# Narrow attention layers: half of each score round copied to SBUF by ScalarE, masked keys built before the value copies, keys and values of the bias layer made ahead

### What is the reference?

```python
# raw
q = Q.reshape(B, S, 16, 8).transpose(0, 2, 1, 3)      # k, v from the context likewise
scores = einsum('bhqd,bhkd->bhqk', q, k) * 8 ** -0.5
scores = where(causal, scores, lowest); attn = softmax(scores)
x = x + einsum('bhqk,bhkd->bhqd', attn, v)
# bias
qh, kh, vh = layernorm(x) @ Wq.T + bq, ctx @ Wk.T + bk, ctx @ Wv.T + bv
x = x + softmax(where(causal, qh kh / sqrt(8), -inf)) vh @ Wo.T + bo
```

### Which lines change?

1. **Half of each round to SBUF.** VectorE no longer reduces four banks in one or two instructions. It reduces banks 0 and 1 from PSUM (`n_half`), while ScalarE copies banks 2 and 3 to a double buffer `halves` in SBUF (`copy_half`, `n_copied`), which VectorE then reduces (`n_max`). The next round waits for `n_half` and `n_copied`.
2. **Order of a step.** `turn_queries(n)` and `queries_out(n)` move from the start of the step after to the end of the step that makes the maxima.
3. **Masked keys first.** The value copies leave `own_parts` for `own_values(m)`, behind `key_forms(m)`. The masking multiply of `KMS` gets a second operation, the addition of a zero from a column `zero1`.
4. **Bias layer.** The whole context is loaded into the space of the "rows" layer's weights while ffn1 runs. `ahead_of_all` makes keys (4 products of 128x512) and values (16 of 128x128) of all batches after ffn1's last TensorE work and ahead of the wait for the layer's start; ScalarE moves them to SBUF (8 copies of 128x512). The value bias is added by GpSimd in `own_values`. The context slices, their copies, and the per-batch key and value products are gone.

```diff
             def scores(n, k):
...
-                    if n >= 1:
-                        pe.wait_ge(n_max, 3 * A.g(n - 1) + 3)
-                else:
-                    pe.wait_ge(n_max, 3 * A.g(n) + k)
+                if n + k >= 1:
+                    pe.wait_ge(n_half, 3 * A.g(n) + k)
+                    pe.wait_ge(n_copied, 3 * A.g(n) + k)
...
+            def copy_half(n, k):
+                at = 3 * A.g(n) + k
+                act.wait_ge(n_s, at + 1)
+                if 3 * n + k >= 2:
+                    act.wait_ge(n_max, at - 1)
+                act.activation(halves[:, at % 2, :], psum[:, 2 * GROUP:4 * GROUP], ACT.Copy).then_inc(n_copied, 1)
...
             def maxima(n, k):
-                dve.wait_ge(n_s, 3 * A.g(n) + k + 1)
+                at = 3 * A.g(n) + k
+                dve.wait_ge(n_s, at + 1)
...
+                reduce_half(n, k, 0, psum[:, 0:2 * GROUP]).then_inc(n_half, 1)
+                dve.wait_ge(n_copied, at + 1)
+                reduce_half(n, k, 2, halves[:, at % 2, :]).then_inc(n_max, 1)
...
-                    last = pool.tensor_scalar(KMS[:, s, :], src, slabmask[:, s:s + 1], None, ALU.mult)
+                    last = pool.tensor_scalar(KMS[:, s, :], src, slabmask[:, s:s + 1], zero1[:],
+                                              ALU.mult, ALU.add)
...
+            def own_values(m):
+                if biased_kind:
+                    pool.wait_ge(pre_out, 4 + m // 2 + 1)
+                else:
+                    pool.wait_ge(nat_in, 16 * (m + 1))
                 if m >= 2:
                     pool.wait_ge(n_av, 2 * A.g(m - 2) + 2)
...
+            def ahead_of_all():
+                pe.wait_ge(w_in[layer_of[A.kind]], 16 * 9)
+                pe.wait_ge(ctx_all_in, 16)
+                for n, home in enumerate(AHEAD):
+                    pe.matmul(bank[home][:], WK[:], ctx_all[:, n * GROUP:(n + 1) * GROUP],
+                              start=True, stop=True).then_inc(pre_done, 1)
+                for n, home in enumerate(AHEAD):
+                    pe.wait_ge(pre_out, n + 1)
+                    for t in range(TPG):
+                        last = pe.matmul(bank[home][:, t * P:(t + 1) * P],
+                                         ctx_all[:, (TPG * n + t) * P:(TPG * n + t + 1) * P], WV[:],
+                                         start=True, stop=True)
+                    last.then_inc(pre_done, 1)
```

More of the change, by code:

```diff
@@ L340, in turn_norm, with queries, queries_by_token @@
                 last.then_inc(n_ln, 1)
-            def keys_and_queries(m):
-                pe.wait_ge(ctx_ready, A.ctx + m + 1)
-                pe.matmul(bank[3][:, SEQ:2 * SEQ], WK[:], ctxT[:], start=True, stop=True)
+            def ahead_of_all():
[11 more added lines that the diff above has]
+                    last.then_inc(pre_done, 1)
+            def queries(m):
                 pe.wait_ge(n_xnT, A.g(m) + 1)
                 pe.matmul(bank[3][:, 0:SEQ], WQ[:], XO[:, 0:SEQ], start=True, stop=True).then_inc(n_kq, 1)
[L348 to L351, removed]
+            def queries_by_token(m):
                 for i in range(TPB):
@@ L464, in turn_back @@
                 last.then_inc(n_back, 1)
+            if biased_kind:
+                ahead_of_all()
             if A.stages:
@@ L469, in narrow_tensor @@
                 pe.wait_ge(const_in, 16 * 4)
+            pe.wait_ge(zeros_done, A.zeros)
             if biased_kind:
-                pe.wait_ge(w_in[layer_of[A.kind]], 16 * 9)
-            pe.wait_ge(zeros_done, A.zeros)
+                pe.wait_ge(pre_out, 8)
             turn_norm(0)
             if biased_kind:
-                keys_and_queries(0)
-                values_and_queries(0)
+                queries(0)
+                queries_by_token(0)
             for b in narrow_steps():
                 n, m = b + 1, b + 2
-                if b >= 0:
[L480 to L492, removed]
+                for k in range(3):
+                    if n < BATCH:
+                        scores(n, k)
+                    if b >= 0:
+                        turned_scores(b, k)
+                if b >= 0:
                     weighted(b, 0)
@@ L586, in narrow_scalar @@
                     norm_out(m)
-                    if biased_kind:
-                        keys_and_queries(m)
+                if n < BATCH:
+                    queries_out(n)
+                if biased_kind and m < BATCH:
+                    queries(m)
             if biased_kind:
@@ L680, in narrow_vector @@
             if biased_kind:
-                values_and_queries(0)
+                queries(0)
             for b in narrow_steps():
                 n, m = b + 1, b + 2
-                if m < BATCH:
-                    if b == -1 and not A.stages:
+                if m < BATCH and b == -1:
+                    if not A.stages:
                         dve.wait_ge(x_rest_in, 16)
-                    norm_stats(dve, A, m) if b == -1 else None
+                    norm_stats(dve, A, m)
                 if n < BATCH:
@@ L695, in narrow_vector @@
                     normalise(m)
-                    context(m)
+                    if not biased_kind:
+                        context(m)
                 if n < BATCH:
@@ L1172, in start_vector @@
         def start_vector(dve, A):
-            take_context(dve, A, 0)
+            if A.kind != "bias":
+                take_context(dve, A, 0)
             norm_stats(dve, A, 0)
```

124 lines of the change are left out of this document (73 added, 51 removed).

### What does the profiler show before the change?

One profiled execution on the slowest core, in us unless ns is written; L12 is line 12 of the kernel. 1 busy time (PEld: TensorE's weight loads), 2 busy tenths in 40 slices (PEclk: granted clock), 3 DMA queues, 4 the chain that ended last, 5 costly groups with the idle time before them and its releaser, 6 DMA issues.

```text
span 1726.7 us, 28570 instructions
## 1 busy us (share of the span) xinstructions
PE 1472.2 (85%) x9445; PEld 923.3 (53%) x9457; DVE 1094.5 (63%) x2396; ACT 892.7 (52%) x1947; POOL 705.5 (41%) x1039
## 2 busy tenths in 40 slices
PE   5787689999999577777867887699899999996898
PEld 1444346666666456666744444444466666665343
DVE  4544437777777699999954552533477777776444
ACT  1444346666666377777724444233366666663222
POOL 5443115444444489889843331100154444442000
PEclk9999699999999889999989999699999999998999
DMA  1006100000000000000000000000000000000000
GB/s 59 16 13 221 55 3 4 4 3 3 3 3 4 1 1 1 1 0 0 1 7 7 7 7 2 25 0 0 3 4 4 3 3 3 3 0 1 0 12 12
DMA packets 13669, 21.73 MB, mean 13 GB/s; under 512 B 3200, under 2 KB 10256, under 8 KB 13072
## 3 DMA queue, kind: packets, MB, share of 16 engines
q1 hardware_dynamic: 13584, 20.63, 3.4%
HBM read 19.58 MB, written 1.05 MB: 12 GB/s over the span
## 4 chain that ended last, share of the span: by engine, by line
PE 52%; DVE 25%; ACT 9%; issue 7%; POOL 5%; DVEq 0%; ACTq 0%; DMA 0%; SPq 0%; POOLq 0%
DVE sb_VP L649 6%; ACT sb_both L969 5%; PE bank L909 5%; PE bank L887 5%; PE bank L872 4%; DVE sb_both L1742 4%; PE bank L384 3%; DVE bank L1049 3%; POOL sb_QT L733 3%; PE bank L1781 3%; PE bank L860 3%; PE bank L1961 3%; PE bank L839 3%; DVE sb_wneg L1051 2%; PE bank L390 2%
## 5 line engine op out<-in xcount | busy, mean ns | idle before, releaser
L1117 POOL TENSOR_TENSOR sb_both<-sb_both,sb_winv 128x512 f32<-128x512 f32 x256 | 260.8, 1040 | 362.3 <-DVE sb_winv L1056 362.3
L1669 POOL TENSOR_TENSOR sb_KM<-sb_OT 128x1024 f32<-128x1024 f32 x128 | 240.1, 1912 | 31.4 <-DVE sb_both L1742 27.4
L969 ACT ACTIVATE sb_both<-bank,sb_wneg 128x256 f32<-128x256 f32 x512 | 235.1, 475 | 29.1 <-DVE sb_wneg L1051 28.8
L1573 PE MATMUL bank<-sb_ident,sb_both 128*128 128x128 f32 x1024 | 141.6, 288 | 60.1 <-DVE sb_both L1742 37.7
L649 DVE TENSOR_REDUCE sb_VP<-bank 128x8 f32<-128x2048 f32 (+1 forms) x64 | 111.1, 1758 | 94.8 <-PE bank L390 94.8
L1742 DVE SCALAR_TENSOR_TENSOR sb_both<-sb_KM,sb_best,bank 128x1024 f32<-128x1024 f32 x128 | 158.5, 1274 | 10.2 <-ACT bank L1644 10.2
L1573 PEld LDWEIGHTS bank<-sb_ident,sb_both 128*128 128x128 f32 x1024 | 120.2, 148 | 75.5 <-DVE sb_both L1742 49.2
L1051 DVE TENSOR_REDUCE sb_wneg<-bank 128x4 f32<-128x1024 f32 x128 | 156.8, 1225 | 4.4
L909 PE MATMUL bank<-sb_QT,sb_VP 128*64 128x256 f32 x1024 | 138.8, 392 | 19.0 <-DVE sb_QT L1063 13.3
L872 PE MATMUL bank<-sb_KM 64*128 64x256 f32 x1024 | 145.2, 402 | 4.9 <-ACT sb_both L969 4.9
L1644 ACT ACTIVATE bank<-sb_KM 128x1024 f32<-128x1024 f32 x128 | 129.8, 1024 | 36.0 <-DVE sb_both L1742 32.2
(11 more groups left out here) (257 smaller groups left out, 2760.4 us busy)
## 6 DMA issues: line engine op xcount, KB each, us to landing
sb_ctxT_in<-in_ctxT SPq DMA_DIRECT2D x32, 128.0 KB, 2.3
sb_F<-in_F SPq DMA_DIRECT2D x2, 1024.0 KB
sb_XO<-in_ctx SPq DMA_DIRECT2D x8, 128.0 KB, 2.0
sb_WQ<-in_WQ SPq DMA_DIRECT2D x2, 512.0 KB, 5.8
sb_WK<-in_WK SPq DMA_DIRECT2D x2, 512.0 KB, 6.8
sb_WV<-in_WV SPq DMA_DIRECT2D x2, 512.0 KB, 7.6
sb_WO<-in_WO SPq DMA_DIRECT2D x2, 512.0 KB, 8.5
sb_WKQ<-in_WKQ SPq DMA_DIRECT2D x1, 1024.0 KB, 9.1
```

Of the source, the lines that this page charges most:

```text
L969: last = act.activation(PRW[:, t % 4, h, i, :], s[:, h, i, :], ACT.Exp, bias=wneg[:, t % 4, h, i:i + 1], accum_out=wsum[:, t % 4, h, i:i + 1])
L1117: pool.tensor_tensor(p, p, winv[:, t % 4, :, i:i + 1].broadcast_to([P, 2, SEQ]), ALU.mult).then_inc(w_norm, 1)
L1573: last = pe.matmul(weight_bank(c), gated[:, h % 4, c * P:(c + 1) * P], ident[:], is_transpose=True, start=(h == 0 and c % 4 == 0), stop=(h ...
L1669: pool.tensor_tensor(dst, s[:, h, 0, :].unsqueeze(2).broadcast_to([P, NK, NK]), s[:, h, 1, :].unsqueeze(1).broadcast_to([P, NK, NK]), ALU. ...
```

### How fast was the old version?

| what | value |
|---|---|
| median of 3 runs | 1729.38 us (1728.06 to 1730.84) |
| span of the profiled execution | 1726.7 us, some 2.7 us below the median; no device time of its own is on record for that execution |
| busy: PE, DVE, ACT, POOL | 1472.2 (85%), 1094.5 (63%), 892.7 (52%), 705.5 us (41%) |
| raw layer | from the start to about 191 us |
| bias layer | about 880 to 1079 us |

### What happened to the run time?

Faster: a run takes 3.1% less time than it did.

The changed kernel takes 1677.72 us (median of 4 runs, 1670.91 to 1680.21), the kernel before 1730.11 beside it (4 runs): a ratio of 0.9689, interval 0.9667 to 0.9711, so 52.4 us less. The forecast was 1683 us, with a range of 1670 to 1706. The profiled execution has a span of 1678.4 us, 48.3 less than before; its time of 1680.21 us is the longest of the four.

The account below looks back on a forecast made before the run. Bound: TensorE and VectorE taking turns on banks 0 to 3, with `weighted` and masked keys in line between batches. Savings of 22.7 (raw) and 23.5 us (bias), 46.2 together, take 1729.4 to 1683 us, range 1670 to 1706.

Parts of the forecast that it names:

- A raw batch, forecast 16.9 us: Steady raw layer, TensorE as the bound: 15.7 of work, 0.36 + 0.66 of bubbles, 0.15 for handing over.
- The two bubbles: TensorE waits for exponentials in a raw batch: 0.36 us before the second turned scores, 0.66 before `weighted(b,1)`.
- the 0.15 for handing over: Term of a raw batch: 0.15 us for handing over, added to TensorE's work and bubbles.
- Raw layer in all, 22.7: Raw layer saving of 22.7 us: six batches 18.9, first three rounds 2.4, stretch behind the last scores 1.4.
- The masks: Masked keys in a raw batch: done at 12.3, or 13.8 at the old price, needed at 16.8; either costs nothing.
- The thin margin of 0.15 us: Raw batch: VectorE's first half ends at 11.0, in time for `weighted(b,0)` by 0.15 us, the thinnest margin.
- The bias layer, 23.5: Bias layer saving of 23.5 us: six batches 16.3, first step 6, end 1.4, start cost 0.2.
- the addition that the prediction named: Bias batch: next scores wait for the addition of the output product (L636), 0.9 us of waiting.
- The late start: Rival, chance 0.12: products ahead of the bias layer run at 1.2 GHz, 1683 + 7 = 1690 us.
- VectorE late: Rival, chance 0.14, VectorE or ScalarE late: second half at 2.29, +0.9 a batch; copy at 1.88, +0.3; both 1700 us.
- The slower clock: Rival, chance 0.05: TensorE bounds both layers, so its clock counts in full; at 35% at 1.2 GHz, 1746 us.
- More is gained: Rival, chance 0.06: a denser TensorE stays at 2.4 GHz, so the stretches at 1.2 GHz fall away: 1670 us.

Follow-up runs that it names:

- the runs of the order and of the form: Changed kernel with raw-layer value copies ahead of masked keys again: 1680.04 us; changed kernel with the masking multiply without the added zero: 1676.31 us.
- the doubled run: Changed kernel with the second half's reduction reading its 1024 elements twice, same maxima: 1683.74 us, ratio 0.9727.
- the experiment that put idle time back: Changed kernel with raw-layer value copies ahead of masked keys again and masks without the added zero in both layers: 1702.83 us, ratio 0.9833.
- the values in the gaps: Changed kernel with the bias layer's four value blocks made behind its first three score rounds instead of in front: 1672.19 us, ratio 0.9663.

### Why was the prediction right?

**A raw batch, forecast 16.9 us: 16.48.** The two bubbles are there, at 0.59 and 0.46 us where 0.36 and 0.66 stood: 1.05 against 1.02, each off by 0.2 and, by luck, in opposite directions. The mis-sized terms are TensorE's work, 15.43 and not 15.7, and the 0.15 for handing over, of which nothing is seen: 15.43 and 1.05 are the whole 16.48. The copy (1.02 us, taken 1.03) and the second half (1.21, taken 1.22) were bounded from other rows and right within 0.01:

```profile
L579 ACT ACTIVATE sb_xnT_all<-bank x48: 1017/1024/1025, 15.9 to 1002.5; 128x1024 f32<-128x1024 f32 x48
L688 DVE TENSOR_REDUCE sb_VP<-sb_xnT_all x48: 1209/1211/1222, 17.1 to 1003.6; 128x4 f32<-128x1024 f32 x32, 128x8 f32<-128x1024 f32 x16
L771 POOL TENSOR_SCALAR sb_QT<-sb_ctxT,sb_slabmask,sb_zero x32: 554/560/612, 9.2 to 124.5; 128x256 f32<-128x256 f32 x32
```

These rows give min, median and max ns of one line each. No second-half reduction took over 1222 ns, with masks beside it or not, so the rule of the Trainium skill weighed in the prediction ("SBUF — State Buffer", "Who interferes with whom") agrees with the trace here.

**Raw layer in all, 22.7: 27.7.** Six batches gave 22.6 instead of 18.9: 6 x 0.42 = 2.5 from the batch, and 1.1 since the 2.5 us at 1.2 GHz were only 1.4 (the second interval, 17.89 against 16.48). The first step gave 2.6 for 2.4, with luck, as the same code took 0.75 us more in another execution. The end gave 2.5 for 1.4: up to the start of the last batch's turned scores it went as forecast (17.28 us, forecast 17.3), and the other 1.1 come from the clock, which stood at 1.2 GHz for some 10 us there before (178 to 188 us) and for some 6 after (152 to 158).

**The masks.** That they leave the chain and that either form then costs nothing is shown by the runs of the order and of the form. Undone together they cost 27 us beside the run of the changed kernel, more than the 14 that their lengths give; 10 of the rest are the clock.

**The thin margin of 0.15 us** before `weighted(b, 0)` was real, and thinner still. VectorE's half ends 0.26 us before `weighted(b, 0)` starts in the changed kernel (107.12 and 107.38 us), and in the doubled run, where `weighted` waits for it, 0.25 us pass from its end to the start, so next to nothing is left. More work on VectorE used it up and cost 0.44 a batch.

**The bias layer, 23.5: 23.2 by the account**, if its start is taken at the 1.2 us that it took longer from ffn1's last product (10.95 against 9.73) and not the whole of 2.7. Its terms were off and, by luck, evened out. The batch is 18.93 for 19.15 (the prediction's own terms, 18.2 and 0.9, give 19.1), with its wait at 0.84 for 0.9 (behind L655 of VectorE, the queries, and not the addition that the prediction named), the six saved 17.9 for 16.3. The first step saved 7.2 for 6, in an execution of 14.64 us; another took 17.81. The start was forecast at 0.2: the products took 7.2 us for 6.9, and from them to the first scores passed 3.7 us, not 2.4, as the chain has ScalarE's last value copy and VectorE's token-order queries in it. At the end the 1.4 came (the run with keys batch by batch, whose last rounds stay at 2.4 GHz, takes 34.9 us there against 36.2 before), but in the changed kernel the last rounds fell to 1.2 GHz, as they had not in the kernel before, and lost 2.1.

**The rivals.** The late start through products at 1.2 GHz did not occur: they ran at 2.4 GHz. The start was late by 1.0 us all the same, through the way from the products to the first scores (3.7 us for 2.4). VectorE late did not occur, and has the price that the doubled reduction shows. The slower clock came only in the experiment that put idle time back. "More is gained" came true in part: the steady raw batches had no stretch at 1.2 GHz but the one behind the first step.

**The sum, 46.2: 48.3 in the profiled spans, 52.4 in the medians.** That the spans are so near is partly luck: the raw layer gave 5.0 us more than forecast, the bias layer 0.3 less, and the layers that no edit touched took 2.6 us longer in this execution. The 4.1 us between spans and medians are the choice of executions: the profiled one of the changed kernel took 2.5 us more than its median, and the span of the kernel before, with the 1.8 us that lie between span and time in the other executions, is 1.6 us below its median. Undone one at a time, the copies are worth some 24 us, the masks' place and form 27 (10 of it the clock), the keys ahead 6 to 7, the query transpose nothing. That is more than 52; each was measured with the others in place, and how they share the gain is not shown.

### What carries over to other kernels?

Where two engines take turns on the same banks, let an engine with room take half of the data out, so that both reads run side by side and the banks are free when the later one ends (here 1.23 us after the round, where one engine alone took 2.30); the forecast then is a list of the bottleneck's own work and of the waits that it can't fill. Look in a step for work that stands behind a wait that it doesn't need, on each in-order engine, before making that work faster: here the form of the masks was worth nothing once their order was right. A longer operation on one engine can also lower TensorE's clock, as 1.44 us more of masks did here, so price an idle gap of TensorE at its length and at what may follow it.

### What did the hardware show?

- Behind an idle gap of 2.23 us in each batch the granted clock fell to 1.2 GHz for 3.4 us, beginning 0.48 us after the work had resumed, which cost 1.64 us a batch. Gaps of 2.10 us in the kernel before were followed by 1.2 GHz in one of six raw batches, gaps of 0.5 to 0.9 us in the changed kernel's steady batches never.
- The same kernel's first steps took 16.25 and 17.0 us in two executions of the raw layer, 14.64 and 17.81 of the bias layer; with the values in the gaps, whose raw layer is the changed kernel's, the first took 12.96. In a raw layer's first step the granted clock reads 1.00 even where the scores take 2.09 us, so the level is seen in the instructions' times. The moment at which the clock rises weighs more than most of the edits tested.
- GpSimd's tensor_scalar on 128x256 takes 560 ns with two operations (multiply, add) and 920 with the multiplication alone. Why is not known.
- VectorE's tensor_reduce over 1024 elements a partition takes 1211 ns from SBUF and 1226 from PSUM: the place hardly matters.
